# Fused attention kernel on eight cores: one-row convolution bias, last layer's end in three pieces, search bias added at a copy, another order of steps

### What does this kernel compute?

```python
x = x + _L0_xattn_ref(_layernorm(x), ctx, ctx, ...)   # delays found by correlation of spectra
x = x + _L0_ffn_ref(_layernorm(x), ...)               # two layers: local attention, then a gated FF
x = x + _L1_xattn_ref(_layernorm(x), ctx, ...)        # two-way attention, gate
x = x + _L1_ffn_ref(_layernorm(x), ...)               # ternary weights, conv of 3 taps, silu, ternary weights

# _L0_xattn_ref: q, k, v projected with biases bq, bk, bv
qf = jnp.fft.rfft(qt); kf = jnp.fft.rfft(kt)
c = qf.real * kf.real + 1j * -(qf.imag * kf.imag)
corr = jnp.fft.irfft(c, n=Lq)                          # mean over heads, top 9 delays, softmax, shifted sum of v

# _L0_ffn_ref, one of its two layers
q, k = l2norm(q) * qs, l2norm(k) * ksc                 # then rotary tables, windows of 64
attn = softmax(where(mask, -max, q @ k.T * 8)); x = x + (attn @ v) @ wo
a, g = split(layernorm(shift(x)) * lg + lb) @ w1 + b1  # hidden 341 wide
x = x + (a * gelu(g)) @ w2 + b2

# _L1_ffn_ref
h = bit_linear(x, w1)                                  # tokens rounded to 127 steps, weights to -1, 0, 1
h = depthwise_conv1d(h, conv_w, conv_b); h = silu(h)   # hidden 512 wide
return bit_linear(h, w2)                               # hidden rounded to 127 steps of its largest entry
```

### What was edited?

- **Bias row.** `parts` is gone. SP loads one fp32 row, and `hb` is one fp32 product of a row of ones with it (L1893).
- **Pieces.** Batch 1 of the last layer is cut into 256, 128 and 128 columns (`PIECES`); batch 0 stays at two halves. `h`, `am`, `hq`, `hqT` and `hb` follow.
- **Search bias.** The bias of the keys' spectra is no product of PE any more; DVE adds it in the pass that copies the projected spectra out, from 129 more columns of the first weights' load.
- **Spectra.** The product and its sum are one DVE instruction a batch, with an accumulated output.
- **Single steps.** `small`, `magnitudes`, `tables`, `rounding` and `taps` are cut into steps of their own (`scaled`, `bounded`), for q1 and q2 or layers 0 and 1 apart. The floor under the square sums (`ssqc`) and the scaling of the maxima go to POOL for keys not in `ON_VECTOR`; for one hidden part, `gu.0.0.0`, ACT adds the bias in a copy and POOL multiplies.
- **Engines.** More steps are in `EITHER`. DVE takes up `yT.0.0`, `yT.1.0`, three `hT`, `zT.0`, `a.0`, `dT.1`, `add.0.0.1`, `nm.0.0.0`, `pv.1.1`, two more `oT` and two more `tap`; it gives up `pT.0.1.1`, and of `wo`, `pT` of layer 1, `hq` and `hqT` it takes others.
- **Order.** `ORDER` is another list throughout, with 18 `warm` steps in place of 20.

```diff
+PIECES = (((0, 256), (256, 512)), ((0, 256), (256, 384), (384, 512)))
...
-    lbias warm.0 sst warm.1 exp.0 lcw lw1.1 lconv lrows sct sb sxn stx spk spq wvo small sco vhat wt xb coef warm.2 qs
...
+    sst warm.0 warm.1 sxn exp.2 warm.2 warm.3 xb warm.4 warm.5 sct stx sb spk spq wvo sco vhat small.0 lbias lcw wt
+    small.1 warm.6 lq coef warm.7 lrows agg.0 qs magnitudes.1 ks vr norm.0 tables.0 vg mask.0.0 yT.0.0 agg.1
...
+EITHER = ("wo", "nm", "pT", "pv", "tk", "tq", "oT", "add", "sm", "hqT", "hq", "kn", "tap", "yT", "hT", "zT", "a", "p1T", "dT", "ss", "gu")
...
-            sp.dma_start(weight("corr_w")[:, 0:256], packed("corr_w")[:, 0:256]).then_inc(kq_loaded, 16)
+            sp.dma_start(weight_span("corr_bk", "corr_w")[:, 0:385], packed("corr_bk", "corr_w")[:, 0:385]).then_inc(kq_loaded, 16)
...
-                sp.wait_ge(pool_set, 1)
-                for n in range(3):
-                    sp.dma_start(conv_rows[32 * n:32 * n + 1, :], row("conv_b")).then_inc(conv_loaded, 16)
+                sp.dma_start(conv_row[:, :], row("conv_b")).then_inc(conv_loaded, 16)
...
+                if ("ss", l, b, part) not in ON_VECTOR:
+                    pool.tensor_scalar(ssqc[:, b, heads, 0], ssq[:, b, heads, 0], 1e-24, None, ALU.max).then_inc(psteps.sem, 1)
+                    pool.wait_ge(*psteps.next())
...
+            def scaled_maxima(l, b, s):
+                if ("sm", l, b, s) in ON_VECTOR:
+                    return
+                heads = slice(HALF * s, HALF * s + HALF)
+                pool.wait_ge(*smax_ready.after(l, b, s))
+                pool.wait_ge(*rnorm_ready.after(l, b, 0))
+                pool.tensor_tensor(nmax[:, b, heads], smax[:, b, heads], rnorm[:, b, s:HEADS:2], ALU.mult).then_inc(
+                    pool_nmax_ready.sem, 1)
...
+            def gated_hidden(l, b, j):
+                if ("gu", l, b, j) in ON_VECTOR:
+                    return
+                rows = HT[j]
+                pool.wait_ge(*banks.taken("gu", l, b, j))
+                pool.tensor_tensor(gel[0:rows, j, b, :], up[0:rows, j, b, :], gel[0:rows, j, b, :], ALU.mult).then_inc(
+                    pool_gated_ready.sem, 1)
...
-                dve.tensor_copy(spec_product[:, :, :], banks.of("spk")[:, 0:NB * 128].rearrange("p (b e) -> p b e", b=NB)).then_inc(
-                    *banks.frees("spk"))
+                dve.scalar_tensor_tensor(spec_product[:, :, :], weight("corr_bk").unsqueeze(1).to_broadcast([128, NB, 128]),
+                                         weight("sums"), banks.of("spk")[:, 0:NB * 128].rearrange("p (b e) -> p b e", b=NB),
+                                         ALU.mult, ALU.add).then_inc(*banks.frees("spk"))
...
-                product = spec_product[:, :, :].rearrange("p b c -> p (b c)")
-                dve.tensor_tensor(product, banks.of("spq")[:, 0:NB * 128], product, ALU.mult).then_inc(*banks.frees("spq"))
-                dve.wait_ge(*banks.taken("spq"))
-                dve.tensor_reduce(spec[:, :], spec_product[:, :, :], AX.X, ALU.add).then_inc(spec_ready, 1)
+                for b in range(NB):
+                    last = dve.scalar_tensor_tensor(spec_product[:, b, :], banks.of("spq")[:, b * 128:b * 128 + 128], 1.0,
+                                                    spec_product[:, b, :], ALU.mult, ALU.mult, accum_out=spec[:, b:b + 1])
+                last.then_inc(*banks.frees("spq"))
...
-            def conv_bias_parts():
-
-                dve.wait_ge(pool_set, 1)
-                dve.wait_ge(conv_loaded, 48)
...
-                dve.tensor_tensor(conv_rest[:, :], conv_rows[:, :], conv_cast[:, :], ALU.subtract).then_inc(dsteps.sem, 1)
...
+            def tokens_in(l, b):
+
+                dve.wait_ge(*banks.full("yT", l, b))
+                dve.wait_ge(pool_set, 1)
+                u = banks.of("yT", l, b)
+                dve.tensor_copy(yT[0:64, b, 0:T], u[0:64, 0:T])
...
+                lo, hi = PIECES[b][x]
+                found = am[:, (0, 1, 7)[x], :]
...
+                if not last_piece(b, x):
+                    dve.scalar_tensor_tensor(am[:, 6, :], found, 1.0 / 127.0, before, ALU.mult, ALU.max).then_inc(
+                        largest_yet_ready.sem, 1)
+                    return
+                dve.scalar_tensor_tensor(am[:, 3, :], found, 1.0 / 127.0, before, ALU.mult, ALU.max).then_inc(
                     hidden_step_ready.sem, 1)
...
+                if ("gu", l, b, j) not in ON_VECTOR:
+                    act.activation(up[0:rows, j, b, :], banks.of("gu", l, b, j)[0:rows, 128:256], ACT.Identity,
+                                   bias=b1[0:rows, l, 0, j:j + 1]).then_inc(*banks.frees("gu", l, b, j))
...
-                for unit, row, bias in (("spk", 3, 1), ("spq", 2, 0)):
-                    pe.matmul(banks.of(unit)[:, 0:NB * 128], corr_rows[:, row, :],
-                              corr_rows[:, bias, :].unsqueeze(1).to_broadcast([128, NB, 128]), start=True, stop=False,
-                              skip_group_check=True)
+                pe.matmul(banks.of("spq")[:, 0:NB * 128], corr_rows[:, 2, :],
...
-                pe.wait_ge(conv_ready, 1)
-                pe.matmul(banks.of("h", b, x)[:, 0:256], ones_b[:, :], conv_parts[:, 256 * x:256 * x + 256], start=True, stop=False,
+                pe.wait_ge(pool_set, 1)
+                pe.wait_ge(conv_loaded, 16)
+                lo, hi = PIECES[b][x]
+                pe.matmul(banks.of("h", b, x)[:, 0:hi - lo], ones[0:1, :], conv_row[:, lo:hi], start=True, stop=False,
                           skip_group_check=True)
```

310 lines of the change are left out of this document (174 added, 136 removed).

### What does the profiler show before the change?

The page is one execution under the profiler, slowest core; times in us unless marked ns, Lnnn a source line. Parts: engine busy times, 40 slices in busy tenths (PEclk is TensorE's granted clock), DMA queues, the critical chain, the costliest instruction groups (busy, mean ns, idle before and its releaser), DMA issues.

```text
span 102.8 us, 1993 instructions; the slowest of 8 cores (100.9 to 102.8 us)
## 1 busy us (share of the span) xinstructions
PE 90.3 (88%) x604; PEld 63.7 (62%) x604; DVE 75.5 (73%) x245; ACT 58.9 (57%) x171; POOL 42.9 (42%) x75
## 2 busy tenths in 40 slices
PE   6199798999898788997999994899989899998978
PEld 1079457664383546785874852659779778776643
DVE  3221774679999897898999999977455667885571
ACT  0511013276644979963656679999865765546260
POOL 5320400226998944202089989643253440220000
DMA  1999992004989900000000000000000000000001
GB/s 49 164 224 296 235 308 77 0 10 103 240 199 316 352 26 0 6 0 0 0 3 0 0 6 3 0 0 0 0 6 0 0 0 3 0 6 0 0 0 51
DMA packets 3833, 6.90 MB, mean 67 GB/s; under 512 B 464, under 2 KB 2155, under 8 KB 3823
## 3 DMA queue, kind: packets, MB, share of 16 engines
q1 hardware_dynamic: 3082, 5.91, 20.7%
q10 hardware_dynamic: 741, 0.87, 3.6%
HBM read 6.65 MB, written 0.13 MB: 66 GB/s over the span
## 4 chain that ended last, share of the span: by engine, by line
PE 37%; DVE 23%; DMA 12%; issue 11%; ACT 11%; SPq 4%; POOL 1%; ACTq 0%; DVEq 0%; POOLq 0%
DMA q_weights<-weights_in 9%; ACT prob L1261 4%; DMA ctx_all<-context_in 4%; DVE smax L989 3%; PE bank L1663 3%; PE bank L1624 3%; PE bank L1826 3%; PE bank L1641 3%; DVE t_sin L970 2%; DVE t_cos L969 2%; PE bank L1444 2%; SPq L629 2%; DVE ssq L956 2%; PE bank L1416 1%; PE bank L1417 1%
## 5 line engine op out<-in xcount | busy, mean ns | idle before, releaser
L1261 ACT ACTIVATE prob<-bank,nmax,rnorm 128x128 f32<-128x128 f32 x32 | 14.2, 459 | 2.8 <-DVE nmax L999 2.8
L726 POOL TENSOR_TENSOR rstd<-meanvar,minus_half 128x1 f32<-128x1 f32 x10 | 5.5, 552 | 22.0 <-DVE meanvar L798 21.9
L732 POOL TENSOR_TENSOR rnorm<-ssqc,minus_half 128x8 f32<-128x8 f32 x8 | 13.2, 1652 | 2.9 <-DVE ssqc L958 2.9
L1416 PE MATMUL bank<-zeros 128*128 128x512 bf16 x20 | 8.1, 403 | 1.0 <-DVE zeros L1192 1.0
L1556 PE MATMUL bank<-wqk_weights,yT 128*128 128x512 f32 x16 | 8.0, 607 | 0.2 <-ACT yT L1231 0.2
L1417 PE MATMUL bank<-zeros 128*128 128x512 bf16 x20 | 8.1, 404 | 0.0
L754 POOL TENSOR_TENSOR prob<-prob,rinv 128x256 f32<-128x256 f32 x10 | 6.0, 612 | 4.4 <-DVE rinv L1007 4.4
L1381 ACT ACT_TABLE_LOAD x4 | 5.1, 1283 | 3.4 <-issue 3.3
L1236 ACT ACTIVATE sq<-bank 128x512 f32<-128x512 f32 x8 | 4.8, 598 | 3.2 <-PE bank L1556 3.2
L1663 PE MATMUL bank<-hT,w_weights 128*128 128x128 f32 (+1 forms) x48 | 6.6, 280 | 0.0
L1261 ACT ACTIVATION_READ_ACCUMULATOR prob<-bank,nmax,rnorm 128x1 f32 x32 | 6.6, 205 | 0.0
(11 more groups left out here) (274 smaller groups left out, 236.4 us busy)
## 6 DMA issues: line engine op xcount, KB each, us to landing
wqk_weights<-weights_in SPq DMA_DIRECT2D x2, 512.0 KB, 9.8
tap_w<-rows_in SPq DMA_DIRECT2D x1, 768.0 KB, 7.1
w_weights<-weights_in SPq DMA_DIRECT2D x2, 341.0 KB, 9.6
cw_weights<-weights_in SPq DMA_DIRECT2D x1, 640.0 KB, 10.5
wv_weights<-weights_in SPq DMA_DIRECT2D x2, 256.0 KB, 8.4
wo_weights<-weights_in SPq DMA_DIRECT2D x2, 256.0 KB, 9.1
q_weights<-weights_in SPq DMA_DIRECT2D x1, 512.0 KB, 9.1
w_weights<-weights_in SPq DMA_DIRECT2D x2, 192.0 KB, 6.5
```

The source lines that it names most:

```text
L732: pool.tensor_tensor(rnorm[:, b, heads], ssqc[:, b, heads, 0], minus_half[:, :], ALU.pow).then_inc(rnorm_ready.sem, 1)
L1261: last = act.activation(prob[:, b, s, h, :], banks.of("sim", l, b, s)[:, h * 128:h * 128 + 128], ACT.Exp, bias=nmax[:, b, n:n + 1], scale= ...
L1416: pe.matmul(u[:, :], zeros[:, :], zeros[:, :].unsqueeze(1).to_broadcast([128, 4, 128]), start=True, stop=True).then_inc(*banks.fills("warm ...
```

### What were the times without the change?

| | us |
|---|---|
| median of 2 runs (104.72 and 104.9) | 104.81 |
| the profiled execution, time of the slowest core | 104.6 |
| its span from first to last instruction, core 5 | 102.8 |
| spans of the eight cores | 100.9 to 102.8 |

### What did the forecast say?

It took DVE, with PE just behind, to bound the two layers, and an engine-to-engine chain before 20 and after 76 us; -3.05, -0.45 and +0.3 gave -3.2, so 101.4, or 101.6 on the median, range 99.7 to 103.5.

### Faster or slower?

Faster: a run takes 3.7% less time than it did.

| | us |
|---|---|
| the changed kernel, median of 11 runs | 101.28 (100.79 to 102.87) |
| the kernel before, median of 10 runs beside them | 105.44 (104.72 to 106.5) |
| ratio | 0.9626, 95% interval 0.9591 to 0.9662 |
| forecast | 101.6, range 99.7 to 103.5 |
| profiled execution after, and its span | 101.4, 99.6 |

The kernel is faster by 3.7%, 3.9 us of 105.4 (3.6 to 4.3). The forecast was 3.2 us. First the page's busy times, which answer to the earlier trace rows; the third line is TensorE's granted clock in 40 equal slices.

What follows compares the result with a forecast made beforehand.

Steps and rivals of the forecast that it cites:

- Front, -2.6: Start to `sco`: zero products raise PE's clock before the context lands, and fewer bias products remain; 2.6 us earlier.
- Rival 1: PE's clock stays low in the front, so its -2.6 becomes about +0.1; 104.2 us, chance 0.07.
- Given back, +0.55: Behind `sco`, before 21 us: a magnitude pass and value rows on DVE delay the first norm; 0.55 us lost.
- late weights, +0.3: Layer 0's wqk lands later behind 427 KB more of loads, delaying the first keys' projection; 0.3 us, bounds 0 to 0.8.
- The rival's wait for q: Rival of late weights: loads share more bandwidth, or late q holds DVE ahead of norm.0; +1.2, 102.8 us, chance 0.12.
- Up to hm.0.0, +1.26: Layer 0 up to hm.0.0: DVE takes over add.0.0.1 (0.69) and nm.0.0.0 (two of 0.28); 1.26 us more.
- The conv parts, 3.1 us: End of layer 0: six DVE passes directly ahead of hm.0.1 are gone, taking 3.1 us off DVE.
- Layer 1 and the attention, +0.35, -0.2 and +0.65: POOL's ssqc and a table load, +0.35; DVE's oT copies, -0.2; attention's znT.1, rounding and fp32 bias products, +0.65.
- The last piece, -0.45: Last layer: batch 1 ends with 128 columns, shortening silu, largest-entry pass and turned copy; -0.45 (+0.2 to -0.6).
- Rival 5: PE's clock falls by the taps, without dummies before h.1.2; 24 slow records cost 6.5 us, 108.1 us, chance 0.04.
- Rival 3: The layers give it back: with less on DVE, PE or POOL's inverse norms become the bound; +1.3, 102.9, chance 0.17.

Runs made afterwards that it cites:

- E2: The changed kernel without four of its six pairs of zero products ahead of the context's transform; ratio to the kernel before 0.9795.
- E7: The changed kernel with the magnitude passes over q1 and q2 put back where the kernel before has them; ratio to the kernel before 0.9746.
- E3: The kernel before without the six DVE passes over the bias rows, with fp32 bias products instead; ratio to the kernel before 1.0092.
- E9: The changed kernel with two hidden-part products of batch 1 ahead of layer 1's first keys' projection; ratio to the kernel before 0.9761.
- E8: The changed kernel with the six bias-row passes put back on DVE ahead of hm.0.1, result unused; ratio to the kernel before 0.9958.
- E4: The changed kernel with batch 1 of the last layer in two halves again; ratio to the kernel before 0.9713.
- E11: The changed kernel once more, nothing altered; ratio to the kernel before 0.9607.

### Why was the prediction right in its total, and where it was not?

The time came out at 101.28 against 101.6, inside the range, and the shift of 3.9 us against 3.2 (interval 3.6 to 4.3) is larger than I said: 3.2 lies outside its interval. Two terms of it were wrong by 1.8 and 2.0 us, in opposite directions, so the total is partly luck.

| start of | forecast shift | median of cores | slowest core |
|---|---|---|---|
| `sco` | -2.6 | -1.5 | -2.5 |
| first square sum, layer 0 | -1.75 | -1.5 | -1.7 |
| hm.0.0 | -0.5 | -2.5 | -2.55 |
| first square sum, layer 1 | -3.55 | -3.8 | -3.8 |
| first weighting, layer 1 | -3.2 | -3.3 | -3.3 |
| moments behind mix.1 | -2.75 | -3.2 | -3.4 |
| the store | -3.2 | -3.7 | -3.4 |

(The forecasts of the sum, with its +0.3 for the loads from the second row on.)

- **Front, -2.6: right on the slowest core, and right in the larger part of its cause.** The zero products bring 1.2 of the 1.5 us by the median and 1.6 of the 2.5 us on the last core (E2), more there since they also hide part of the spread of the context's landing. Rival 1 is out. That `sco` stood at 11.92 on one core and at 10.10 on another was not in my sum; it held since it was made on the slowest core of that profile.
- **Given back, +0.55: wrong; late weights, +0.3: too small.** The stretch behind `sco` grew by 0.44 us by the median and by 0.8 on the slowest core, which looks like the sum of the two. But a core without a late load gives back 0.04 (11.14 against 11.10, in E2 on five cores), so the passes that I had put in the way of the first norm cost nothing there, and the rest is late loads as far as a wait names it: 0.5 to 0.8 us for wqk on four cores and 0.68 for q on one of them. `sco` comes earlier and the loads don't. The rival's wait for q exists, at half its price.
- **Up to hm.0.0, +1.26: wrong, it is -0.78.** The step that failed is "DVE takes over add.0.0.1 and nm.0.0.0". They are there, but the list left out what goes: the two magnitude passes. E7 measures them at 1.11 us. In the kernel before four cores also waited for q's load ahead of them, which is 0.25 us by the median (18.85 against 18.60). And what stays of the list is 0.58 instead of 1.26, for which the four floor passes L958, gone to POOL, are the likely reason. The three make up the 2.0 us. A list of what DVE gains and loses has to be made over the same stretch for both kernels, and I made it only from 42.20 us on.
- **The conv parts, 3.1 us, "directly ahead of hm.0.1": wrong.** Their removal alone is worth 0.47 us there (E3), as PE and ACT bound hm.0.1. I had read a full DVE as a DVE that bounds. From hm.0.0 to the first square sum of layer 1 the forecast was -3.05, the measured value -1.24: 0.18 in the first part, and 1.06 from PE's order (E9), which the forecast didn't have as a term. That removal still matters in the changed kernel: E8 shows that there its place is taken by passes that DVE needs, and the six would cost 2.4 us.
- **Layer 1 and the attention, +0.35, -0.2 and +0.65 together +0.8: it is 0.0 up to mix.0 and +0.43 from there to mix.1**, inside the bounds that I gave each. Of the +0.43 the third piece's bias product is 0.23 (E4); that an fp32 bias product on PE's way costs something was right. In E3 one costs 0.55 us on the way to the taps, more than the 0.35 that I had. What the other 0.20 are, no run shows.
- **The last piece, -0.45: the stretch behind mix.1 gives -0.50, but not as I had it.** The piece wins 0.86 there (E4), and the rest of this stage's order costs 0.36, which I had put at nothing.
- **Rival 5, the late fall of the clock, is real and small.** It was priced as a fall on the chain of the whole kernel at 6.5 us. It happens on single cores for a few microseconds and costs 1.0 us. The kernel before has it too: in 9 of 11 executions beside E11 a core was below 0.985. The Trainium skill (TensorE: Matmul & The Clock Gate, Part 1: The HAM clock gate) says that the low clock comes back when TensorE idles. E8 agrees, with its pause at 44 to 45.8 us; the spell of core 2 in the changed kernel began while PE was busy for 1.91 of the 2 us from 84 us, so a pause just ahead is not needed for a fall. From 78 to 80 us PE was busy for only 1.11 of 2 there, but so it was on core 5, whose clock stayed up. What starts those I couldn't settle.

Rival 3, that the layers give it back, didn't come: of the 3.8 us at the first square sum of layer 1 all are still there at mix.0; what is lost goes between mix.0 and mix.1, not in the layers.

### What carries over to other kernels?

A busy engine isn't the bound: before pricing passes that are taken off a full queue, follow the instruction behind them to what else it waits for, here through wo, oT and pT to PE. Then compare both kernels' lists over the same stretch, between two instructions that every path goes through, or what was moved out of sight is missed. With eight cores, read the start of one instruction on all of them: the spread in the front (2.0 us before, 0.6 after) was worth 1.0 of the 2.5 us on the last core. Read the shortest case of a stretch beside the median: the shortest says what the work costs, and the difference is waiting. And a product that is moved off one batch's path may stand on the other's.

### What did the runs show of the hardware that I had not expected?

- A pause of PE can cost about 1 us more behind it: with PE busy for 0.46 to 0.50 of 1.8 us, seven of eight cores had a low clock within the next 5 us, for about 1 us of their time on most of them, and the eighth had none (E8).
- Spells of low clock come on single cores, at 15, 20, 39 or 86 us in the profiles and in most executions of either kernel, each worth 1.0 us on a core of the changed kernel (99.6 against 98.6). As the slowest core sets the time, they are in most of the measured times.
- An fp32 product of one row of ones with 256 columns takes 0.69 us for its two records (E3), against 0.60 for the two of the front's bias product over 128 rows and 0.27 for a bf16 one over 96: one row is no cheaper than 128.
- The accumulating multiply on DVE takes 0.29 us for 128 columns, and its sum 0.08 behind that.
